# Decoder layer with eight experts: routing in two groups of batches, and a separate table for the spill tiles

**Profiler page.** How to read it: one execution, slowest core, us unless ns; L and a number is a source line. 1 busy time by engine, 2 the same in 40 slices (tenths; PEclk the granted TensorE clock), 3 DMA queues, 4 the chain that set the end, 5 groups by cost and what they waited for, 6 DMA issues and landing times. The chain is left out here.

```text
span 184.6 us, 4115 instructions
## 1 busy us (share of the span) xinstructions
PE 154.9 (84%) x1474; PEld 136.7 (74%) x1474; DVE 126.9 (69%) x345; ACT 97.1 (53%) x260; POOL 70.5 (38%) x112
## 2 busy tenths in 40 slices
PE   6699979998799899898884418689999999999920
PEld 6588857886788698696672318689999999899920
DVE  0205786676998977866966397399988887877730
ACT  2256656577778977975940600865445534344300
POOL 4292133343513351352031007711564554344352
PEclk9999999999999999999998556999999999999985
DMA  4999999389459697599610001320213961000000
GB/s 135 307 299 327 374 261 224 122 275 381 160 141 267 192 261 248 175 279 313 246 45 28 25 0 30 90 56 4 57 29 143 379 246 54 32 5 21 14 18 17
DMA packets 17258, 28.98 MB, mean 157 GB/s; under 512 B 1696, under 2 KB 13240, under 8 KB 16849
## 3 DMA queue, kind: packets, MB, share of 16 engines
q1 hardware_dynamic: 15280, 25.88, 45.6%
q0 software_dynamic: 1280, 2.25, 4.3%
q10 hardware_dynamic: 672, 0.52, 1.0%
HBM read 23.66 MB, written 2.17 MB: 140 GB/s over the span
## 5 line engine op out<-in xcount | busy, mean ns | idle before, releaser
L682 DVE TENSOR_TENSOR w_all<-w_all 128x1024 bf16<-128x1024 f32 x32 | 39.1, 1238 | 0.0
L349 POOL TENSOR_TENSOR st<-st 112x1 f32<-112x1 f32 (+2 forms) x27 | 9.9, 368 | 69.6 <-DVE st L662 69.6
L590 ACT ACTIVATE work<-bank,b1T 128x128 f32<-128x128 f32 (+1 forms) x88 | 23.8, 358 | 24.1 <-PE bank L1184 24.1
L456 ACT ACTIVATE w_all<-w_all 128x1024 f16<-128x1024 f32 x32 | 33.3, 1054 | 0.3 <-DVE w_all L682 0.3
L1182 PE MATMUL bank<-work,w_all 128*128 128x128 f16 (+1 forms) x176 | 26.4, 212 | 2.1 <-DVE work L882 2.1
L456 ACT ACTIVATE work<-bank 128x224 f32<-128x224 f32 (+3 forms) x43 | 16.2, 378 | 22.2 <-PE bank L956 15.8
L1184 PE MATMUL bank<-work,w_all 128*128 128x128 f16 (+1 forms) x176 | 26.4, 212 | 0.0
L1183 PE MATMUL bank<-work,w_all 128*128 128x128 bf16 (+1 forms) x176 | 26.4, 212 | 0.0
L1199 PE MATMUL bank<-w_all,work 128*128 128x256 f16 (+1 forms) x88 | 24.1, 273 | 0.0
L1200 PE MATMUL bank<-w_all,work 128*128 128x256 f16 (+1 forms) x88 | 24.0, 273 | 0.0
L1201 PE MATMUL bank<-w_all,work 128*128 128x256 bf16 (+1 forms) x88 | 24.0, 273 | 0.0
(11 more groups left out here) (167 smaller groups left out, 316.7 us busy)
## 6 DMA issues: line engine op xcount, KB each, us to landing
w_all<-in_L_ffn_w SPq DMA_DIRECT2D x32, 512.0 KB, 10.4
w_all<-w_all SPq DMA_DIRECT2D x3, 1024.0 KB, 6.1
work<-in_ctx SPq DMA_DIRECT2D x8, 375.0 KB
x_rows<-x SPq DMA_DIRECT2D x8, 112.0 KB, 9.6
work<-in_x SPq DMA_DIRECT2D x1, 448.0 KB, 9.2
work<-in_x SPq DMA_DIRECT2D x1, 336.0 KB, 5.5
wqk_s<-in_L_attn_W_qk ACTq DMA_DIRECT2D x1, 256.0 KB, 3.7
w_all<-in_L_xattn_Wq SPq DMA_DIRECT2D x1, 256.0 KB, 6.1
```

Source lines behind the costliest of these rows:

```text
L456: return act.activation(dst, src, ACT.Copy, scale=scale)
L590: last = act.activation(hid[:, c * P:c * P + height(i)], bank[h][:, k * P:k * P + height(i)], ACT.Relu, bias=bias)
L682: dve.tensor_tensor(low(i // 4, i % 4, 0, QW), raw(i, 0, QW), high(i // 4, i % 4, 0, QW), ALU.subtract).then_inc(s["lo_ready"], 1)
```

**Old kernel.**

- median of 3 runs: 186.92 us (186.51 to 187.92)
- the profiled execution, own time: 186.29 us
- its span: 184.6 us
- PE busy: 154.9 us (84%)
- DVE busy: 126.9 us (69%)
- ACT busy: 97.1 us (53%)
- POOL busy: 70.5 us (38%)

**Reference program.**

```
x = layernorm(x + self_attention(x))                # causal, alibi
x = layernorm(x + cross_attention(ctx, x))          # ctx: 8 x 375 x 256
logits = x @ gate_w.T + gate_b + expert_bias        # 8 experts
e = argmax(logits)
y = relu(x @ w1[e] + b1[e]) @ w2[e] + b2[e]         # 256 -> 1024 -> 256
x = layernorm(x + y)
```

**Patch.** The routing is done in two groups, batches 0 to 4 during the last turns of the attention and 5 to 7 behind it. The table of the eight experts' tiles is made from the ranks and the one-hot columns alone. The number of spill tiles, their experts and their slots are worked out later, the slots in tile 2, the spill table in tile 5 on VectorE, its product in tile 6 on TensorE; the gathers of the spill tiles wait for it. Two of the four casts of hidden values to float16 in each tile go from VectorE to ScalarE. The second tile's rows are transposed and split in the middle of the first tile. Some of the weight splits are moved.

```diff
-        HIGH_MIDDLE = [0, 1, 1, 1, 1, 1, 1, 1, 0]
-        HIGH_LATE = [1, 0, 1, 0, 1, 0, 1, 0, 0]
+        HIGH_MIDDLE = [0, 1, 1, 1, 1, 1, 1, 0, 0]
+        HIGH_LATE = [1, 1, 1, 0, 1, 0, 0, 0, 0]
-        LOW_EARLY = [0, 1, 1, 1, 1, 1, 1, 1, 0]
-        LOW_LATE = [3, 1, 2, 1, 2, 1, 2, 1, 0]
+        LOW_EARLY = [0, 1, 1, 1, 1, 1, 1, 0, 0]
+        LOW_LATE = [3, 2, 2, 1, 2, 1, 2, 0, 0]
+        EARLY = B - 3
...
@@ GpSimd, tiles
-                if i + RING < ALWAYS:
+                if i + RING < E:
...
                 scatter(i)
+                if 4 <= i < 4 + ALWAYS - E:
+                    pool.wait_ge(s["rows_in_ready"], 2)
+                    pool.wait_ge(s["y3_ready"], i - 3 + E - RING)
+                    gather(i - 4 + E)
...
@@ ScalarE, tiles: in relu_half(i, e, h), after the activations
+                q = 2 * h + 1
+                act.wait_ge(s[f"h{q}_ready"], i + 1)
+                copy(quarter(hid_hi[i % 2], q, i), quarter(hid, q, i)).then_inc(s[f"hi{q}_ready"], 1)
...
+                if i == 0:
+                    rows_hi(1)
                 relu_half(i, e, 0)
-                if i + 1 < ALWAYS:
+                if 1 <= i < ALWAYS - 1:
                     rows_hi(i + 1)
                 relu_half(i, e, 1)
-                if i == 1:
+                if i in (0, 1):
                     split_hi(1)
...
@@ VectorE, attention
+            def choose(b0, b1):
+                n = b1 - b0
+                at, peak, chosen = hot[:, b0:b1, :], top[:, b0:b1], pick[:, b0:b1]
+                dve.wait_ge(s["gate_psum"], b1)
...
+                dve.tensor_tensor(logit[:, b0:b1, :], bank[0][...], rows(gb[:, :], n), ALU.add).then_inc(s["logit_ready"], 1)
+                dve.wait_ge(s["logit_ready"], 1 if b0 == 0 else 2)
+                need(do(dve.tensor_reduce(peak, logit[:, b0:b1, :], AX.X, ALU.max)))
+                need(do(dve.tensor_tensor(at, logit[:, b0:b1, :], cols(peak, E), ALU.is_equal)))
+                need(do(dve.tensor_tensor(at, at, rows(back, n), ALU.mult)))
+                need(do(dve.tensor_reduce(chosen, at, AX.X, ALU.max)))
+                dve.tensor_tensor(oh16[:, b0:b1, :], cols(chosen, E), rows(back, n), ALU.is_equal).then_inc(s["hot_ready"], 1)
+                need(do(dve.tensor_tensor(slot16[:, b0:b1, 1, :], cols(chosen, E), rows(back, n), ALU.is_equal)))
+                dve.tensor_tensor(slot16[:, b0:b1, 0, :], slot16[:, b0:b1, 1, :], cols(token[:, b0:b1], E), ALU.mult)
+
+            def positions(g):
...
+                dve.wait_ge(s["rank_psum"], g + 1)
+                need(do(dve.tensor_tensor(rank[:, b0:b1, :], oh16[:, b0:b1, :], found.rearrange("p (b e) -> p b e", e=E), ALU.mult)))
+                need(do(dve.tensor_reduce(mine[:, b0:b1], rank[:, b0:b1, :], AX.X, ALU.add)))
...
                 if n < B:
                     split_lo(LOW_EARLY[n])
+                if n == B - 1:
+                    choose(0, EARLY)
+                if n == B:
+                    positions(0)
+                    for b in range(3):
+                        place(b)
                 if n >= 1:
...
                     ln_apply(2, x2[(n - 1) % 2][:, :], y2[:, :], S, n - 1).then_inc(s["x2_ready"], 1)
...
@@ VectorE, behind the attention: the chain of 30 operations of lines 787 to 867 goes
+            for b in range(3, EARLY):
+                last = place(b)
+            last.then_inc(s["table16_ready"], 1)
+            choose(EARLY, B)
+            positions(1)
+            for b in range(EARLY, B):
+                last = place(b)
+            last.then_inc(s["table16_ready"], 1)
...
             dve.wait_ge(s["table_psum"], 1)
+            sort_rows(bank[2][:, 0:2 * E], E, 0)
-            split_lo(3)
+            owners()
+            split_lo(2)
...
@@ VectorE, tiles
+                if i == 0:
+                    rows_lo(1)
                 split_hidden(i, 0)
                 if i >= 2:
                     finish_rows(i - 2)
                 split_hidden(i, 1)
-                if i + 1 < ALWAYS:
+                if i == 6:
+                    dve.wait_ge(s["spill_psum"], 1)
+                    sort_rows(bank[3][0:HALF, 0:2 * SPILL], SPILL, E)
+                if 1 <= i < ALWAYS - 1:
                     rows_lo(i + 1)
                 split_hidden(i, 2)
                 split_hidden(i, 3)
-                if i < 4:
+                if i < 2:
+                    split_lo(2)
+                if i == 2:
+                    spill_slots()
+                if i in (3, 4):
                     split_lo(1)
+                if i == 5:
+                    spill_table()
...
@@ TensorE
+                if n == B:
+                    early_ranks()      # behind the last out2 product, ahead of flip_x2(B - 2)
...
             pe.wait_ge(s["table16_ready"], 1)
-            for b in range(B):
-                last = mm(bank[7][:, 0:2 * COLS], place16[:, b, :], slot16[:, b, :, :]...)
+            for b in range(EARLY):
+                table(b)
+            pe.wait_ge(s["table16_ready"], 2)
+            for b in range(EARLY, B):
+                last = table(b)
...
                 for h in range(2):
                     first_product(i, h, ...)
-                if i + 1 < ALWAYS:
+                    if i == h == 0:
+                        flip_rows(1)
+                if i == 6:
+                    pe.wait_ge(s["spill16_ready"], 1)
+                    for b in range(B):
+                        last = mm(bank[3][0:HALF, 0:2 * SPILL], spill_place16[:, b, :], spill_slot16[:, b, :, :]...)
+                    last.then_inc(s["spill_psum"], 1)
+                if 1 <= i < ALWAYS - 1:
                     flip_rows(i + 1)
```

More of the change, by code:

```diff
@@ L182, in decoder_layer @@
         y3n = [room.take(P, D) for u in range(2)]
-        routing = Room()
-        place16 = routing.take(S, B, P, dt=F16)
-        slot16 = routing.take(S, B, 2, COLS, dt=F16)
+        place16 = work[0:S, 4352:4352 + B * P // 2].bitcast(F16).rearrange("p (b n) -> p b n", n=P)
+        slot16 = sc[:, 0:B * E].bitcast(F16).rearrange("p (b t e) -> p b t e", b=B, t=2)
+        spill_place16 = x1b[2][:, :].bitcast(F16).rearrange("p (b n) -> p b n", n=HALF)
+        spill_slot16 = pT[:, 0:B * SPILL].bitcast(F16).rearrange("p (b t c) -> p b t c", b=B, t=2)
         bank = [stack.enter_context(nc.psum_tensor(f"bank{n}", [P, 512], F32)) for n in range(8)]
@@ L205, in decoder_layer @@
             x2T_psum x2T_ready gate_psum logit_ready
-            route route2 hot_ready rank_psum table16_ready table_psum used_ready
+            route route2 hot_ready rank_psum table16_ready table_psum spill16_ready spill_psum used_ready
             rows_in_ready rows_out_ready spill_in0 spill_in1 spill_in2
@@ L255, in height, with quarter @@
             return P if i < E else HALF
+        def quarter(v, q, i):
+            return v[:, q * QF:(q + 1) * QF].rearrange("p (c n) -> p c n", n=P)[:, :, 0:height(i)]
         def first_weights(i, at, n, part):
@@ L442, in _ @@
                 scatter(i)
+                if 4 <= i < 4 + ALWAYS - E:
+                    pool.wait_ge(s["rows_in_ready"], 2)
+                    pool.wait_ge(s["y3_ready"], i - 3 + E - RING)
+                    gather(i - 4 + E)
+                if i == 4:
+                    pool.wait_ge(s["rows_out_ready"], 2)
             with ExitStack() as deeper:
@@ L592, in relu_half @@
                         last.then_inc(s[f"h{c // 2}_ready"], 1)
+                if i >= 2:
+                    act.wait_ge(s["y3_psum"], i - 1)
+                q = 2 * h + 1
+                act.wait_ge(s[f"h{q}_ready"], i + 1)
+                copy(quarter(hid_hi[i % 2], q, i), quarter(hid, q, i)).then_inc(s[f"hi{q}_ready"], 1)
             act.wait_ge(s["gwT_ready"], 1)
@@ L735, in _, with do, need @@
                     ln_apply(1, x_all[:, n - 1, :], y1[:, :], S, n - 1).then_inc(s["x1_ready"], 1)
+            order = [0]
+            def do(ins, *after):
+                order[0] += 1
+                ins.then_inc(s["route2"], 1)
+                return order[0]
+            def need(n):
+                dve.wait_ge(s["route2"], n)
+            hot = y1[:, 0:B * E].rearrange("p (b e) -> p b e", e=E)
+            rank = y1[:, B * E:2 * B * E].rearrange("p (b e) -> p b e", e=E)
+            top, pick, mine = (y1[:, (2 * E + k) * B:(2 * E + k + 1) * B] for k in range(3))
@@ new lines, in choose @@
+            def choose(b0, b1):
+                n = b1 - b0
+                at, peak, chosen = hot[:, b0:b1, :], top[:, b0:b1], pick[:, b0:b1]
+                dve.wait_ge(s["gate_psum"], b1)
+                dve.wait_ge(s["gb_ready"], 1)
+                dve.tensor_tensor(logit[:, b0:b1, :], bank[0][0:S, GATE + b0 * E:GATE + b1 * E].rearrange("p (b e) -> p b e", e=E),
+                                  rows(gb[:, :], n), ALU.add).then_inc(s["logit_ready"], 1)
+                dve.wait_ge(s["logit_ready"], 1 if b0 == 0 else 2)
[6 more added lines that the diff above has]
```

(136 more changed lines are left out.)

**Forecast.** It took a serial chain to bound the kernel around the change, and TensorE in the tiles. Its terms, -3.9 - 0.9 + 0.4 + 1.3 = -3.1 us and a little more, gave 183.4 us, range 181.5 to 185.3 us.

**Outcome.** New time over old: 1.0331, so slower.

| | before | changed | ratio of the two |
|---|---|---|---|
| median | 186.84 us (6 runs) | 194.86 us (6 runs, 191.82 to 195.5) | 1.0331, 95% interval 1.0265 to 1.0396 |
| the profiled execution, own time | 186.29 us | 195.49 us | |
| its span | 184.6 us | 193.7 us | |
| first gather issued at | 111.58 us | 108.50 us | |
| first expert product at | 116.42 us | 114.12 us | |

The change made the kernel 3.3% slower. The ratio rests on the two fast ones of the changed kernel's six runs (191.82 and 192.95 us); the other four, the profiled one among them, took 194.83 to 195.5 us, so its rows add up to more than the ratio.

What follows compares the result with a forecast made beforehand.

Steps and rivals of the forecast that it cites:

- its way to the other side: VectorE's added work and the gather waiting for tile 6's spill table stall TensorE 4 us more, ending at 187.5 us.
- the sum: All terms from the chain ahead through the tiles: -3.9 - 0.9 + 0.4 + 1.3 = -3.1 us, and a little more.
- The new idle time in the tiles: In the tiles, VectorE's added work brings tile 3's low rows about a microsecond late; 1.3 us in all.
- The shorter chain ahead of the tiles: From the last gate product to the expert tiles, fewer dependent VectorE operations; gathers start about 3.9 us earlier.
- 3.4 us were put: From ranks to table operands: about 3.0 us less, another 0.4 us from smaller operands and five table products made ahead.
- The half microsecond from the attention's end: At the chain's start, a 1.22 us subtraction goes and the last batch's residual moves up by about 0.5 us.
- The second tile's rows ahead: At the second tile, rows prepared ahead take out 0.94 us of idle time.
- The rest of the sum: Gathers 3.9 us earlier, 0.9 us from the second tile's rows, against 0.4 us for eight spill products on TensorE.
- The terms without the new idle time: 3.9 us from earlier gathers and 0.9 us from the second tile's rows, less 0.4 us for eight spill products.
- 0.4 us (from 183.8 to 183.4): In tiles 2 to 4, already near VectorE's limit, "a little more" gain beyond the -3.1 us.
- two of eight casts that go to ScalarE: In the tiles, VectorE gives two of eight casts to ScalarE, 0.6 us a tile.

Runs made afterwards that it cites:

- both edits: Changed kernel with the three spill gathers ahead of the scatters of tiles 4 and 5 and weight splits moved out of tiles 0 and 1: 183.55 us, ratio 0.9784.

**Why the prediction was wrong.**

The prediction was 183.4 us, 3.5 us faster; measured were 194.86 us, and the ratio is 1.0331. Point by point:

- **The main cause: the spill tiles' gathers (the three extra tiles of 64 rows) were issued too late.** The change puts each of the three gathers behind a scatter in GpSimd's order and behind the spill table of tile 6. TensorE then waited 2.76 us for the first spill tile's rows and 2.40 us for the last one's, and at half clock a second product behind the first wait took 1.5 us longer. With GpSimd's order alone altered, the gathers ahead of the scatters of tiles 4 and 5, the kernel took 186.11 us (ratio 0.9976), some 6.6 us less. With the gathers at their old place and not waiting for the spill table at all it took 186.15 us (0.9948), so the late table itself cost nothing that could be measured. With the late gathers alone in the kernel before, it took 191.37 us (1.0237). The prediction had a neighbour of this as its way to the other side: gathers that wait for the spill table, and VectorE's added work, for 4 us together; it gave 5 chances in 100 to a time over 1% slower. It did not name the place behind the scatters. The step that failed is the sum: it had no term for when a gather is issued, what stands ahead of it in GpSimd's program, and when TensorE comes for the rows; that term was put at nothing and was 5.2 us of waits and 1.5 us of half clock in the profiled execution. The numbers for it could be had from the kernel before: a gather needed 3.4 us from issue to landing (issued at 111.58, 3.42 us in the chain of waits), a scatter keeps GpSimd for 1.0 us, and the one product that TensorE has left ahead of the first spill tile's rows when the spill table is read is 2.8 us long (154.61 to 157.38). A gather right behind the table about fits into that (with the order altered it did), one behind a scatter does not.
- **The price of a wait was taken as the wait.** The prediction counted idle time alone. The granted clock fell to 0.76 and then 0.50 behind the first wait; in the kernel with two weight splits moved out of the first tiles it fell behind both waits, and cost 3.1 us beside 4.4 us of waits.
- **The new idle time in the tiles, put at 1.3 us, was 2.5 us** (1.07, 1.23 and 0.17 us ahead of the first products of tiles 2, 3 and 4, all waits for the low parts of the rows). The reason given, that the low rows of tile 3 come late since VectorE has two splits in tile 1, held at 1.23 us. Missed was tile 2: ScalarE's own split at the end of tile 0 waits for VectorE's (1.70 us of idle time of ScalarE), and the next tile's hidden values behind it. With two splits moved to where VectorE had time, both waits went and the kernel took 191.4 us (1.0208), about 2.3 us less, which is not clear of the noise. With the gathers ahead of the scatters in both kernels, the same move took the ratio from 0.9976 to 0.9784, about 3.6 us, which is. So this is the second cause and not a part of the first.
- **The shorter chain ahead of the tiles was right in kind; the 3.9 us put for it were 3.1 us at the first gather and 2.3 us at the first expert product.** From the last gate logits to the table's operands it took 6.4 us before (103.57 to 109.97) and 2.65 us after (104.46 to 107.11), 3.75 us less where 3.4 us were put. The half microsecond from the attention's end did not show in this execution, the logits came 0.9 us later. But with an unchanged stage the first gather was issued at 111.58 and at 112.60 us in two kernels with the old routing, and at 108.50 and at 106.45 us in two with the new one, so the start moves by 1 to 2 us from one execution to another. Missed was what TensorE does meanwhile: the first rows needed 3.0 us to landing and were there at 111.5 us, but TensorE was in the products that keep it busy until 111.78 and came for the rows at 112.50, where in the kernel before it had waited 0.51 us for them.
- **The second tile's rows ahead: partly.** The 0.94 us wait ahead of the second tile went. In the profiled changed kernel half clock in tile 0 hid the gain. In three variants that had full clock there, a wait of 0.26 us for ScalarE came instead, and the first products of tiles 0 and 1 took 6.2 us together against 6.9 us before: 0.6 us gained where 0.9 were put.
- **The rest of the sum holds roughly.** With the gathers ahead of the scatters and the splits moved, and all else of the change kept, the kernel took 183.55 us against 187.61 us of the kernel before (ratio 0.9784, interval 0.9741 to 0.9828), 4.1 us less. The terms without the new idle time make 4.4 us less (3.9 + 0.9 - 0.4). That 183.55 lies so close to the predicted 183.4 is chance: the prediction has 1.3 us of idle time in it that this kernel does not have, and 0.4 us (from 183.8 to 183.4) for which it shows no row.
- **A slip without effect on the sum:** the prediction speaks of two of eight casts that go to ScalarE; it is two of four.

The Trainium skill, page "DMA: Bandwidth & Descriptors", section "Anatomy of one DMA — SWDGE (gpsimd) path", states that a DMA has a fixed cost of about 2 us whatever its size, and that its semaphore waits happen on the issuing sequencer before dispatch. This case agrees in kind: from issue to landing the gathers of the changed kernel took 2.7 to 4.5 us, 3.1 us in the median, for 64 KB or 128 KB, and it is these durations that a sum for this kernel needs; and a gather behind a waiting scatter did not start although its own row numbers were there. The Trainium skill, page "TensorE: Matmul & The Clock Gate", Part 1, says that the clock is set by how busy TensorE has been recently; the rows agree, 0.50 behind waits of 2.76 and 2.38 us, though one of 2.40 us was followed by full clock.

**What to carry to other kernels.**

When work is deferred, follow its last product to the engine that consumes it, in that engine's program order, and compare two numbers: when the transfer is issued plus its time to landing, and when the consumer comes for the data. Here the deferred table cost nothing measurable with the gathers that hang on it ahead of the scatters, and the same table with the gathers behind them cost 6.6 us. Price a wait of TensorE at more than its idle time: of the six waits for the spill tiles' rows in these profiles, of 0.79 to 2.76 us, four were followed by the lower clock, which added 1.4 to 1.7 us each.

**What the runs showed of the hardware that was not expected.**

- Waits of 2.76 us (changed kernel), 2.38 and 2.05 us (the kernel with the weight splits moved) and 2.20 us (late gathers in the kernel before) were each followed by half clock, and the second product behind them took 4.0 to 4.3 us in place of 2.6. The wait of 2.40 us in the changed kernel was not (2.6 us), nor was one of 0.79 us. So the fall is not certain at this length.
- In the changed kernel some 4.5 us of the products that keep TensorE busy (107.27 on) and the products of tile 0 did not bring the clock back before about 119 us in the profiled execution, while the kernel whose spill gathers do not wait for the table, with the same products at the same time, ran tile 0 at full clock (113.91 on). In the kernel with GpSimd's order alone altered, tile 0 began at full clock at 111.83 and ran at 0.50 from 113 to 115 us with TensorE busy all the time. What decides between these was not settled.
- The first spill gather took 4.5 us to land in the changed kernel, where the DMA share was 0.70, against 3.2 us or less with the gather ahead of the scatter (share 0.44). What shared the engines is the copy of 1 MB of weights for the last spill tile, which SyncE issues. The gather was issued 0.5 to 0.6 us behind that copy (157.46; 152.31 with the splits moved) where it took 4.5 and 4.2 us, and about 1 us ahead of it (154.31; 151.69 with both edits) where it took at most 3.2 us. That the copy is the cause was not tried.
